# Turning attention's rounded tiles by transposing DMAs instead of on TensorE

**Trace summary.** How to read it: one execution, slowest core, us unless ns; L and a number is a source line. 1 busy time by engine, 2 the same in 40 slices (tenths; PEclk the granted TensorE clock), 3 DMA queues, 4 the chain that set the end, 5 groups by cost and what they waited for, 6 DMA issues and landing times.

```text
span 2415.6 us, 37010 instructions; the slowest of 8 cores (2375.3 to 2415.6 us)
## 1 busy us (share of the span) xinstructions
PE 2083.3 (86%) x11230; PEld 983.6 (41%) x11230; DVE 1814.9 (75%) x3118; ACT 1615.7 (67%) x2494; POOL 1100.6 (46%) x1437
## 2 busy tenths in 40 slices
PE   4999756699999999999998699999994689989995
PEld 2444322244444444444443345555553244444442
DVE  5669868998999999999887658888875445555543
ACT  3666586675656565666886558888885367677664
POOL 4568720345656565565547511111101445555544
PEclk8878888899999999999999899999995799999997
DMA  9788796320303030303457364454365722232111
GB/s 292 220 270 284 245 307 185 119 70 36 96 27 105 27 96 33 91 36 89 166 190 254 142 119 106 110 110 115 75 146 135 162 71 73 102 105 96 71 44 79
DMA packets 185290, 307.81 MB, mean 127 GB/s; under 512 B 107102, under 2 KB 113246, under 8 KB 185100
## 3 DMA queue, kind: packets, MB, share of 16 engines
q1 hardware_dynamic: 174504, 284.99, 39.6%
q10 hardware_dynamic: 4612, 15.22, 1.6%
q0 software_dynamic: 5984, 5.24, 1.5%
HBM read 227.29 MB, written 75.50 MB: 125 GB/s over the span
## 4 chain that ended last, share of the span: by engine, by line
PE 43%; DVE 27%; issue 9%; POOL 8%; ACT 8%; DMA 5%; SPq 1%; ACTq 0%; DVEq 0%; POOLq 0%
PE c_psH L1399 10%; PE c_psO L1434 8%; PE b_psP L1956 5%; PE f_psO L2357 3%; DVE c_cv L1274 2%; PE a_psY L851 2%; PE f_psH L2376 2%; PE b_psP L1964 2%; DVE c_mnb L1288 2%; PE f_psQ L2389 2%; DVE c_w L497 2%; DVE c_mxb L1287 2%; PE f_psO L2406 1%; POOL c_uf L1520 1%; DVE c_cv L1276 1%
## 5 line engine op out<-in xcount | busy, mean ns | idle before, releaser
L1399 PE MATMUL c_psH<-c_xqT,c_w 128*128 128x512 bf16 x2048 | 501.0, 389 | 74.3 <-DVE c_cv L1276 73.4
L1399 PEld LDWEIGHTS c_psH<-c_xqT,c_w 128*128 128x128 fp8e4 x2048 | 198.7, 99 | 334.8 <-issue 121.7
L1181 ACT ACTIVATE c_cv<-c_psH,c_cw 128x512 f32<-128x512 f32 x256 | 175.2, 684 | 196.7 <-PE c_psH L1399 196.4
L1434 PE MATMUL c_psO<-c_w,c_h2b 128*128 128x512 fp8e4 x1024 | 244.8, 386 | 11.6 <-DVE c_h2b L1310 9.7
L1434 PE MATMUL c_psO<-c_w,c_h2a 128*128 128x512 fp8e4 x1024 | 244.2, 383 | 2.1 <-DVE c_h2a L1310 2.1
L1274 DVE SCALAR_TENSOR_TENSOR c_cv<-c_psH,c_cw,c_cv 128x510 f32<-128x510 f32 x256 | 189.0, 738 | 68.9 <-ACT c_cv L1181 67.8
L1844 ACT ACTIVATE b_pr<-b_psS,b_nb,b_scl 128x128 bf16<-128x128 f32 x512 | 193.2, 472 | 65.8 <-DVE b_nb L1895 65.1
L1956 PE MATMUL b_psP<-b_xqT,c_w 128*128 128x512 bf16 x1024 | 233.4, 381 | 4.4 <-ACT b_vtok L1833 3.8
L2195 ACT ACTIVATE f_hs<-f_psH,f_b 128x512 bf16<-128x512 f32 x256 | 167.4, 690 | 91.0 <-PE f_psH L2376 90.2
L1276 DVE SCALAR_TENSOR_TENSOR c_cv<-c_psH,c_cw,c_cv 128x510 f32<-128x510 f32 x256 | 191.5, 748 | 9.1
L1200 ACT ACTIVATE c_ur<-c_uf,cmagic 128x512 f16<-128x512 f32 x256 | 179.5, 712 | 25.2 <-DVE c_h2b L1310 11.8
(11 more groups left out here) (315 smaller groups left out, 4396.1 us busy)
## 6 DMA issues: line engine op xcount, KB each, us to landing
c_h2b<-c_w2t SPq DMA_DIRECT2D x58, 512.0 KB, 5.5
c_xs<-x SPq DMA_DIRECT2D x52, 512.0 KB, 4.6
c_xr<-x SPq DMA_DIRECT2D x32, 512.0 KB, 3.4
x<-c_xr SPq DMA_DIRECT2D x32, 512.0 KB, 2.6
c_h2a<-x SPq DMA_DIRECT2D x8, 2048.0 KB, 10.9
b_ctx<-b_cx SPq DMA_DIRECT2D x32, 512.0 KB, 3.9
c_h2a<-b_ctx SPq DMA_DIRECT2D x32, 512.0 KB, 6.0
a_xs<-x SPq DMA_DIRECT2D x24, 512.0 KB, 7.0
```

The lines of the kernel that those rows point to most:

```text
L1399: ins = E.matmul(h[:], m.w1[:, c, 128 * i:128 * (i + 1)], m.cxqT[k % 2][:, c, :], start=(c == 0), stop=(c == 7))
L1434: ins = E.matmul(o[:, 512 * half:512 * (half + 1)], m.h2[k % 2][:, c, 128 * t:128 * (t + 1)], m.w2[:, c, 512 * half:512 * (half + 1)], sta ...
```

**Old kernel.**

| what | value |
|---|---|
| median of 3 runs | 2404.24 us |
| profiled execution: its time, its span | 2417.31 us, 2415.6 us |
| TensorE matmul busy, share of the span | 2083.3 us, 86% |
| VectorE, ScalarE, GpSimd busy | 75%, 67%, 46% |
| attention with projections, by the first and last L1956 | 1376.5 to 1812.6 us |
| one block in that stretch (1543.0 to 1598.0): TensorE, VectorE, ScalarE busy | 52.33, 45.88, 45.30 us of 55 |
| granted TensorE clock in that block | 1.00 |
| the chain that ended last: TensorE, VectorE, issue | 43%, 27%, 9% |

**Reference program.**

```python
def _act_quant(x):
    s = 127.0 / jnp.clip(jnp.max(jnp.abs(x), axis=-1, keepdims=True), EPS)
    return jnp.clip(jnp.round(x * s), -128, 127) / s
...
def bitlinear(x, w):
    xq = _act_quant(_rmsnorm(x))
    wq = _weight_quant(w)
    return jnp.einsum('bsd,ed->bse', xq, wq)
...
q = bitlinear(x, wq).reshape(B, S, H, Dh)
k = bitlinear(x, wk).reshape(B, S, H, Dh)
v = bitlinear(x, wv).reshape(B, S, H, Dh)
scores = jnp.einsum('bshd,bstd->bsht', q, k) / Dh ** 0.5
attn = jax.nn.softmax(scores, axis=-1)
ctx = jnp.einsum('bsht,bstd->bshd', attn, v)
...
x = x + _layernorm(_L1_attn_ref(_layernorm(x, axis=-1), ...), axis=-1)
```

**Patch.** From the second block on (tile t of 4 and above) ScalarE writes the rounded tile into the lower half of one of four buffers `c_xs`, VectorE (`attn_whole`) subtracts the constant from there into the upper half as bf16, and the sync engine (`attn_cross`) issues a transposing DMA into the projections' operand. TensorE's turns of these tiles, and their uses of the PSUM bank `b_psX`, go. The first block's four tiles keep the old way. `attn_whole` stands at the head of VectorE's slots 11 to 14; `attn_take` stood at their end.

```diff
--- before.py
+++ after.py
@@ -97,6 +97,7 @@
         self.b_S, self.b_nb, self.b_exp = sem("b_S"), sem("b_nb"), sem("b_exp")
         self.b_flip, self.b_prA, self.b_prV = sem("b_flip"), sem("b_prA"), sem("b_prV")
         self.b_av, self.b_cx = sem("b_av"), sem("b_cx")
+        self.b_int, self.b_xb = sem("b_int"), sems("b_xb", 4)
 
         self.o_max, self.o_ss, self.o_small = sem("o_max"), sem("o_ss"), sem("o_small")
         self.o_z, self.o_turn = sem("o_z"), sem("o_turn")
@@ -323,6 +324,8 @@
         bxqT0 = sb("b_xqT0", [128, 8, 512], BF16)
         self.bzt = [sb("b_zt%d" % i, [128, 1024], F16) for i in range(2)]
 
+        self.pz = [b[:].bitcast(F16)[:, 0:1024] for b in self.cxs]
+        self.pq = [b[:].bitcast(BF16)[:, 1024:2048] for b in self.cxs]
         self.bxqT = [bxqT0, sb("b_xqT1", [128, 8, 512], BF16)]
 
         self.pr += [sb("b_pr%d" % i, [128, 4, 128], BF16) for i in range(3, 6)]
@@ -1655,8 +1658,6 @@
         k, i, q = u // 16, u % 16, u - 16 - 7
         if 0 <= q < NQ and in_bankx(q):
             uses.append(("weigh", q))
-        if k + 1 < NW and 11 <= i < 15:
-            uses.append(("turn", 4 * (k + 1) + i - 11))
     return uses
 
 
@@ -1712,6 +1713,12 @@
 def attn_quantise(E, m, s, t):
     k = t // 4
     E.wait_ge(s.q_scale, NW + k + 1)
+    if t >= 4:
+        if t >= 8:
+            E.wait_ge(s.b_int, t - 7)
+        E.activation(m.pz[t % 4], m.bxs[k % 2][:, t % 4, :], AF.Identity, bias=m.cmagic[:],
+                     scale=m.bsm[k % 2][:, 6, t % 4:t % 4 + 1]).then_inc(s.q_z, 1)
+        return
     if t == 0:
         E.wait_ge(s.c_maxT, NW)
     if t == 1:
@@ -1738,6 +1745,22 @@
         E.wait_ge(s.b_pp, 24 * (k - 2) + 24)
     E.tensor_scalar(m.bxqT[k % 2][:, :, 128 * (t % 4):128 * (t % 4 + 1)], m.bpsX, -MAGIC, None,
                     ALU.add)._wait_ge(s.q_turn, 4 + t + 1).then_inc(s.q_take, 1)
+
+
+def attn_whole(E, m, s, t):
+    if t >= 8:
+        E.wait_ge(s.b_xb[t % 4], 16 * (t // 4 - 1))
+    E.tensor_scalar(m.pq[t % 4], m.pz[t % 4], -MAGIC, None, ALU.add)._wait_ge(
+        s.q_z, NT + t + 1).then_inc(s.b_int, 1)
+
+
+def attn_cross(E, m, s, t):
+    k = t // 4
+    if k >= 2:
+        E.wait_ge(s.b_pp, 24 * (k - 2) + 24)
+    E.wait_ge(s.b_int, t - 3)
+    E.dma_start_transpose(out=m.bxqT[k % 2][:, :, 128 * (t % 4):128 * (t % 4 + 1)],
+                          in_=m.pq[t % 4]).then_inc(s.b_xb[t % 4], 16)
 
 
 def attn_replicate(E, m, s, k):
@@ -1785,6 +1808,8 @@
         k, i, q = u // 16, u % 16, u - 23
         if i == 0 and k + 2 < NW:
             attn_fetch(E, m, s, d, k + 2)
+        if k + 1 < NW and 11 <= i < 15:
+            attn_cross(E, m, s, 4 * (k + 1) + i - 11)
         if 0 <= q < NQ and q % 4 == 3:
             t = q // 4
             seq, w = t // 16, t % 16
@@ -1869,8 +1894,6 @@
         if k + 1 < NW and 10 <= i < 14:
             attn_quantise(E, m, s, 4 * (k + 1) + i - 10)
         if k == NW - 1 and i in (8, 10, 12, 14):
-            if i == 8:
-                E.wait_ge(s.q_turn, 4 + NT - 1)
             ctx_squares(E, m, s, (i - 8) // 2, m.bzt[0][:].bitcast(BF16))
 
 
@@ -1922,6 +1945,8 @@
     E.wait_ge(s.c_down, 32 * NW)
     for u in USLOTS:
         k, i, q = u // 16, u % 16, u - 16
+        if k + 1 < NW and 11 <= i < 15:
+            attn_whole(E, m, s, 4 * (k + 1) + i - 11)
         if 0 <= q < NQ:
             attend(q)
         if 0 <= q - 7 < NQ:
@@ -1937,8 +1962,6 @@
                 quant_vector(E, m, s, own, k + 1, i)
             if i == 9:
                 attn_scales(E, m, s, k + 1)
-            if 11 <= i < 15:
-                attn_take(E, m, s, 4 * (k + 1) + i - 11)
         if k == NW - 1 and i in (8, 10, 12, 14):
             ctx_maxima(E, m, s, (i - 8) // 2)
 
@@ -1947,7 +1970,11 @@
     def project(k, i):
         b, j = k % 2, i // 2
         if i == 0:
-            E.wait_ge(s.q_take, 4 + 4 * k + 4)
+            if k:
+                for r in range(4):
+                    E.wait_ge(s.b_xb[r], 16 * k)
+            else:
+                E.wait_ge(s.q_take, 8)
         if i % 2 == 0:
             for nm in "qk":
                 bank = m.psP[BANK[nm, k, i] % 3]
@@ -2021,8 +2048,6 @@
         if k + 1 < NW:
             if i == 9:
                 attn_replicate(E, m, s, k + 1)
-            if 11 <= i < 15:
-                attn_turn(E, m, s, 4 * (k + 1) + i - 11)
 
 
 def attn_gpsimd(E, m, s, own):
```

**Effect.** The kernel now needs 1.5% more time.

The changed kernel takes 2440.84 us (median of 4 runs, 2438.87 to 2441.19) against 2404.64 us: a ratio of 1.0146, 95% interval 1.0132 to 1.0160, so about 36 us slower.

The account below looks back on a forecast made before the run. TensorE was taken as busiest in attention's blocks, with the new ScalarE-VectorE chain setting each next block's start: six blocks times 5 us is 30 us, the 1.8 us saved inside, giving 2433 us, range 2411 to 2451.

Parts of the forecast that it names:

- The turns' 12.6 us: TensorE, slots 10 to 15: four turns of 0.45 us a block removed, 12.6 us over seven blocks if nothing else moves.
- the ring: Serial chain of ScalarE and VectorE: subtraction, maximum, exponential, eviction, next rounding, each waiting for the last; 4.9 us a turn.
- a floor: The 4.9 us a turn as a least value, since slots with query and key evict twice and one copies turned weights.
- Six blocks at about 5 us: Six blocks have attention steps beside the turns; each next block starts about 5 us late, 30 us in all.
- The place of the wait: TensorE at the next block's first projection: the fourth tile lands at 1540.1 us, against a start at 1536.63 before.
- the 3.4 that the forecast gave as the least: Next block's first projection comes at least 3.4 us late, the 1.8 us saved already inside this.
- the block without exponentials stays about even: The block before the six with attention steps beside the turns: about no change in time.
- The other side: ScalarE and VectorE slack hides the ring, DMAs land in time, 12.6 us gained: 2392 us; chance 0.08 for faster by over 0.2%.

**Why the prediction came true, and which steps of it were off.**

**The main cause.** Some 29 of the 36 us that the kernel became slower came because the new subtraction stands at the head of VectorE's slot, ahead of the maximum of the scores, and waits there for the tile that ScalarE rounds at the end of its slot before. ScalarE's exponential needs the maximum, and its next rounding stands behind the exponential: the two engines take turns and neither works ahead. A block took 61.5 us against 56.6 before, and six blocks hold such steps (29.4 us); the other 6 us arise once, in the first step told of below. With the subtraction kept at that place but TensorE turning the tiles as before, a block took 61.2 to 61.8 us, and the kernel 2429.3 us. With the subtraction moved behind the context's scaling in the same slot, and all transposing DMAs kept, a block took 56.2 us and the kernel 2410.3. The Trainium skill ("Perfetto Trace Analysis", section "Tensor Engine Instruction (MATMUL, LD_WEIGHTS)") states that ScalarE, VectorE and GpSimd are strict FIFO, that is, take their instructions in order; the trace agrees for VectorE: VectorE stood idle for 3.70 us before a subtraction while the scores for the maximum behind it had been ready since before that wait.

**The turns' 12.6 us.** The forecast took them as a gain only if nothing else moves. With the subtraction in mid slot and the sync engine's read-back of value rows moved behind the fourth transposing DMA, so that both losses are undone, the kernel took 2403.4 us, the same as before, with 28 tiles' turns less on TensorE. A block gained 0.4 us of the 1.8: TensorE then waited 0.7 us a block for the fourth tile's landing and 0.3 for an eviction.

**The size of the ring.** The forecast put a turn of the ring at 4.9 us, called that a floor, and put the fourth tile's rounding three turns, 14.8 us, behind the first's. In one block of the trace after, the three turns, from one subtraction to the next, took 4.56, 5.10 and 5.47 us. So the sum held and the floor did not: the durations of a turn overlap a little (the eviction in the first turn begins at 1521.82, while the exponential is listed until 1521.94), and the subtraction took 0.43 us and not 0.49. Six blocks at about 5 us were forecast; six times 4.9 us was measured. (2404 and 30 are 2434; the forecast says 2433.)

**The place of the wait.** The forecast let TensorE run freely until the next block's first projection and wait there for the last DMA. Instead it waited all along the ring: 29.0 us for the scaled context, which VectorE does behind the maximum and which frees the one PSUM tile that the products of these slots share. (The bank that the turns gave up is not used for these products; whether that would help was not tried.) When TensorE came to the first projection the tile had landed in all but one of the six blocks, where it waited 0.5 us; the other 5.7 us of its waits for DMAs stand in the first step, ahead of the six. That the estimate of 5 us a block came out is partly luck. In the same block of the trace after the fourth tile landed 24.7 us behind the block's mark (the small product that spreads the scales once a block), and the next projection began 21.4 us behind it before: by the landing alone the start would have been 3.3 us late, about the 3.4 that the forecast gave as the least. It began at 26.4, 5.0 us late, because the ring held TensorE back before it came there.

**The first step was mis-sized.** The forecast gave no reason for its term that the block without exponentials stays about even. From that block's mark to the second block's the step grew by 6.2 us (54.2 to 60.4, mean of eight cores). The forecast looked at ScalarE, VectorE and landing times, and not at the sync engine's own order: the second to fourth transposing DMA stood behind a wait of 3.71 us for value rows to be stored before they are read back, and were then issued one after another over 5.7 us (1410.95 to 1416.68). With that read-back alone moved behind the fourth DMA, the ring kept, the step fell to 53.7 us and the kernel took 2436.1. These 6.2 us are most of the difference between the forecast 2433 and the measured 2440.84 us.

**The other side.** The strongest case for faster, that ScalarE and VectorE have slack to hide the ring, fails on order. After the change both are busy for a little less of the span than before (VectorE 74% after 75%, ScalarE 66% after 67%), and TensorE too (84% after 86%). They have slack, but it lies in the waits on each other.

**What to carry to other kernels.**

On an engine that runs in order, the place of an instruction is part of its cost: put one that waits for another engine's late result behind the work that this other engine needs next, or the two fall into lockstep. When work moves from a compute engine to DMAs, read the issuing engine's queue as well, above all its waits for stores that are read back. And work taken off the busiest engine gains only as far as the wait that then comes last allows.

**What the hardware showed that was not expected.**

Issuing a transposing DMA on the sync engine took 1.2 us at the least, but 2.71 and 1.61 us for the second and third of the first step, issued just behind a read-back of value rows; that the read-back made them longer is not shown. From the start of the issue to landing it took 3.1 us as a median.

TensorE's granted clock fell behind one of the ring's stalls. Windows of the trace after (bounds, length, busy time of each engine, granted clock, share and GB/s of the DMAs):

```profile
1527.00:1531.00 4.00, 1.70 (x14) 0.89 (x12) 1.71 (x5) 2.65 (x6) 0.00 (x0) 1.00 1.44 117
1531.00:1536.00 5.00, 5.00 (x19) 1.97 (x17) 1.69 (x6) 3.65 (x7) 0.00 (x0) 0.66 0.18 33
1536.00:1540.00 4.00, 3.85 (x37) 2.41 (x36) 3.83 (x10) 3.95 (x11) 0.00 (x0) 1.00 0.81 193
```

TensorE had 1.70 us of work in the first window; over the second the granted clock is 0.66 on average, part of it at 1.2 GHz and not at 2.4, and sixteen projection matmuls there take 5.30 us instead of 3.62. It cost nothing that can be seen: this block's step is 61.52 us, and that of a later one, from 1636.58 to 1698.14, 61.56 us, with a granted clock of 1.00 from end to end. The ring set the pace in both.
